# Attention on eight cores: one PSUM bank moved from the scores to the transposes, and value products that wait group by group

## The edit

The transposes get a third bank: groups now turn over banks 6, 7 and 3. The scores turn over banks 0 to 2 in place of 0 to 3. A transpose now waits for the last reader of its bank on both VectorE and ScalarE, since with three banks the two engines alternate on each bank, and the token of a copy is stored by its engine. The value products wait for the copy of their own group, where before the first one waited for the last copies of both engines.

```diff
-    ps_trs = [ps[6].ap(), ps[7].ap()]
+    ps_trs = [ps[6].ap(), ps[7].ap(), ps[3].ap()]
...
             pe.wait(tok_norm_t[j])
+            grp_ev = {}
             for grp in range(nb):
-                bank = 6 + grp % 2
-                tbank = ps_trs[grp % 2]
+                bank = (6, 7, 3)[grp % 3]
+                tbank = ps_trs[grp % 3]
                 pe.wait(br[bank])
+                pe.wait(br_se[bank])
                 for t4 in range(4):
...
-                br[bank] = eng.tok()
-            tok_pT = ve.tok()
-            tok_pT_se = se.tok()
+                if grp % 2 == 0:
+                    br[bank] = eng.tok()
+                else:
+                    br_se[bank] = eng.tok()
+                grp_ev[grp] = (eng.tok())
             tok_pT_buf[tb_] = pe.tok()
...
-            pe.wait(tok_pT)
-            pe.wait(tok_pT_se)
             pe.wait(tok_v_ev)
             pe.wait(br[av_bank])
             for kc in range(4 * nb):
+                pe.wait(grp_ev[kc // 4])
                 pe.op(lambda tt, kc=kc, av_bank=av_bank, nb=nb: tt.matmul(
...
-            scb[j] = [(rb + i) % 4 for i in range(nb)]
-            rb = (rb + nb) % 4
+            scb[j] = [(rb + i) % 3 for i in range(nb)]
+            rb = (rb + nb) % 3
```

## What the kernel has to compute

```python
q = _rmsnorm(x @ wq_a, q_a_ln_w) @ wq_b          # 16 heads of 128 + 64 (rope)
kv = _rmsnorm(compressed_kv, kv_a_ln_w) @ wkv_b  # 16 heads of 128 keys + 128 values
scores = jnp.einsum('bqhd,bkhd->bhqk', qf, kf) * softmax_scale
scores = jnp.where(causal[None, None], scores, jnp.finfo(scores.dtype).min)
attn = jax.nn.softmax(scores, axis=-1)
out = jnp.einsum('bhqk,bkhd->bqhd', attn, v)
return out.reshape(b, s, N_HEADS * D_V) @ wo
```

## Baseline

| | before |
|---|---|
| median of 5 runs | 11159.35 us |
| lowest, highest | 10791.67 us, 11711.97 us |
| the profiled execution's own time | 10808.45 us |
| its span in the profile (slowest core) | 10806.9 us |
| TensorE matmul busy, whole span | 8448.5 us (78%) |
| VectorE, ScalarE busy, whole span | 3101.6 us (29%), 1669.7 us (15%) |
| granted TensorE clock, mean of the eight cores | 0.821 to 0.823 |
| score matmuls, L1352 and L1356 | 609.4 us and 593.9 us busy, 1152 each |
| transposes, L1387 | 541.8 us busy, 4608 matmuls |
| value products, L1414 | 522.8 us busy, 4608 matmuls |
| exponentials, L1370 | 785.3 us busy, 1152 |
| copies to `pT`, L1396 (VectorE) and L1400 (ScalarE) | 440.2 us (640 counted with the same shape) and 297.4 us (512) |

### Its profile

One profiled execution on the slowest core, in us unless ns is written; L12 is line 12 of the kernel. 1 busy time (PEld: TensorE's weight loads), 2 busy tenths in 40 slices (PEclk: granted clock), 3 DMA queues, 4 the chain that ended last, 5 costly groups with the idle time before them and its releaser, 6 DMA issues.

```text
span 10806.9 us, 108771 instructions; the slowest of 8 cores (10719.3 to 10806.9 us)
## 1 busy us (share of the span) xinstructions
PE 8448.5 (78%) x41564; PEld 3929.6 (36%) x41564; DVE 3101.6 (29%) x5382; ACT 1669.7 (15%) x3554; POOL 2416.4 (22%) x3246
## 2 busy tenths in 40 slices
PE   3445677777777777774539999999996999999996
PEld 1222334333344333332214444444443444444443
DVE  4433333333333333332331111111213111111114
ACT  0000233333333333330000000000000000000000
POOL 0022000000000000002223444434442444444442
PEclk7666667666677667667769999999997999999998
DMA  3155100000000000006657777777776777777775
GB/s 92 51 82 65 22 7 12 7 7 7 7 7 13 7 7 7 7 9 114 96 121 72 74 71 72 71 69 69 70 70 116 73 73 71 70 74 70 71 73 96
DMA packets 1712234, 585.65 MB, mean 54 GB/s; under 512 B 1638504, under 2 KB 1689832, under 8 KB 1697392
## 3 DMA queue, kind: packets, MB, share of 16 engines
q0 software_dynamic: 1670192, 425.00, 41.6%
q1 hardware_dynamic: 41536, 153.70, 4.1%
HBM read 952.93 MB, written 50.33 MB: 93 GB/s over the span
## 4 chain that ended last, share of the span: by engine, by line
PE 68%; DVE 13%; DMA 8%; issue 5%; POOL 3%; ACT 3%; DVEq 0%; SPq 0%; ACTq 0%; POOLq 0%
PE ps L827 14%; PE ps L833 14%; PE ps L877 10%; PE ps L1414 5%; PE ps L1356 5%; PE ps L1352 5%; POOL arena L79 3%; PE ps L1265 3%; DVE arena L1396 3%; DMA arena<-wed 3%; PE ps L1387 2%; DVE arena L177 2%; PE ps L1018 2%; DMA arena<-wo 1%; PE ps L356 1%
## 5 line engine op out<-in xcount | busy, mean ns | idle before, releaser
L827 PE MATMUL ps<-arena 128*128 128x512 bf16 x7040 | 2682.9, 381 | 19.7 <-DMA arena<-weu 19.0
L833 PE MATMUL ps<-arena 128*128 128x512 bf16 x7040 | 2682.5, 381 | 0.0
L877 PE MATMUL ps<-arena 128*128 128x512 bf16 x7040 | 1568.6, 381 | 186.2 <-DMA arena<-wed 103.7
L877 PEld LDWEIGHTS ps<-arena 128*128 128x128 bf16 x7040 | 676.0, 98 | 1078.7 <-issue 311.2
L847 DVE TENSOR_TENSOR arena<-ps,arena 128x512 bf16<-128x512 f32 x440 | 304.4, 692 | 2616.7 <-ACT arena L841 2616.7
L827 PEld LDWEIGHTS ps<-arena 128*128 128x128 bf16 x7040 | 691.9, 98 | 862.7 <-issue 41.4
L833 PEld LDWEIGHTS ps<-arena 128*128 128x128 bf16 x7040 | 691.7, 98 | 837.3 <-issue 15.8
L1370 ACT ACTIVATE arena<-ps,arena 128x512 bf16<-128x512 f32 x1152 | 785.3, 688 | 1089.6 <-PE ps L1356 857.8
L841 ACT ACTIVATE arena<-ps 128x512 bf16<-128x512 f32 x440 | 262.7, 597 | 4407.8 <-PE ps L833 4407.7
L79 POOL DMA_DIRECT2D arena<-weg x704 | 547.7, 778 | 1260.8 <-PE ps L833 1260.8
L79 POOL DMA_DIRECT2D arena<-wed x768 | 581.2, 771 | 1067.1 <-PE ps L877 1008.3
(11 more groups left out here) (151 smaller groups left out, 6309.0 us busy)
## 6 DMA issues: line engine op xcount, KB each, us to landing
arena<-weg POOLq DMA_DIRECT2D x704, 128.0 KB, 4.5
arena<-weu POOLq DMA_DIRECT2D x704, 128.0 KB, 4.9
arena<-wed POOLq DMA_DIRECT2D x512, 128.0 KB, 3.3
arena<-xb SPq DMA_DIRECT2D x32, 1024.0 KB, 10.3
arena<-xq SPq DMA_DIRECT2D x32, 1024.0 KB, 13.0
arena<-wo POOLq DMA_DIRECT2D x256, 128.0 KB, 4.0
arena<-wqa POOLq DMA_DIRECT2D x192, 128.0 KB, 5.0
arena<-wed POOLq DMA_DIRECT2D x256, 96.0 KB, 3.6
```

Of the source, the lines that this page charges most:

```text
L827: tt.matmul(ps[bg][:, :], wg_sb[:, wb, dc, :], ln2_sb[:, dc, 512 * half:512 * (half + 1)], start=(dc == 0), stop=(dc == 15)),
L833: tt.matmul(ps[bu][:, :], wu_sb[:, wb, dc, :], ln2_sb[:, dc, 512 * half:512 * (half + 1)], start=(dc == 0), stop=(dc == 15)),
L877: wb=wb, nF=nF: tt.matmul(ps[bank][:, :], wd_sb[:, wb, f, :], h_e[:, f, 512 * half:512 * (half + 1)], start=(f == 0), stop=(f == nF - 1)),
```

## Forecast, written ahead of the run

The prediction took TensorE's single order in the attention loop, idle mostly for transpose-bank copies, as the bound. 180 + 140 + 60 = 380 us off 11159 us, rounded up a little for clock, gave 10750 us, range 10350 to 11000 us.

## Measured

The edit saved 6.8% of the run time.

| | before | changed |
|---|---|---|
| median of all runs | 11337.06 us (10 runs) | 10498.68 us (6 runs) |
| lowest, highest | 10791.67, 11711.97 us | 10012.95, 11079.58 us |
| ratio, 95% interval | | 0.9323, 0.922 to 0.9427 |
| core 2, span in the profile | 10806.9 us | 10040.6 us |

The kernel became about 6.8% faster; the time lies inside the predicted range. In many executions of every kernel here, the profiled ones of the changed kernel and of the three experiments among them, the cores of one die had a lower clock, so the ratio counts only executions in which neither die had it, and elsewhere a core, or the median span, of an undisturbed die is compared.

A forecast was written before the change was run, and what follows sets the result against it.

The forecast's parts named there:

- The loop is bound by TensorE's one order, and its waits are for the copies: Attention loop over query tiles: TensorE does everything in one order, idling mostly for copies that empty transpose banks, 482 us.
- Of 238 us of waiting before the value products, 180 go when they wait by group: Value products: the last copy runs behind products of earlier groups, covered from three or four groups on; about 180 us go.
- A third bank takes 140 us of the 244 us before the transposes: Transposes: a third bank lets them run one group further ahead of the copies; 140 of 244 us go.
- The higher clock is worth 60 us, in some of the value products: Value products in the attention loop: a denser TensorE may run some at the higher clock, counted as 60 us.
- Three score banks bring 1.92 us against a hold of 1.67 us, hence no wait: Scores: blocks start every 0.64 us, three banks give 1.92 us against 1.67 us held; next to no wait, 0.25 us spare.
- The feared 430 us: Slower side: exponentials fall behind, 480 score blocks each wait 0.9 us for a bank; about 11430 us, chance of slower 0.02.
- The time: 10750 us, 409 us less: Whole kernel: forecast from the 11159 us median, the 380 us sum rounded up a little for more clock.
- the sum of 380 us: TensorE's path: 180 us before value products, 140 us before transposes and 60 us of higher clock.

## Afterwards

### Why the prediction was right, and which term was too small

The main cause of the gain is TensorE's clock. In the attention loop many short idles, none of the copy waits longer than 1.3 us, went with a granted clock of 0.68 over the stage; with fewer of them it was 0.83, and the stage fell from 3697 to 2934 us on the same core. Of these 763 us, 277 are waits that went, and 486 are time in which TensorE was busy with the same matmuls. By an estimate, some 50 of the 486 us come from runs of matmuls that are no longer interrupted (eight transposes in a row took 0.62 us, two separate groups of four 0.38 us each, and the copy waits became 378 fewer); the other 430 or so are matmuls issued at the higher level more often. That idling sets the clock, and that the clock alone can be worth so much, was shown by putting useless matmuls where TensorE had waited, with every wait kept in the program: the clock of the stage was 0.90, and the kernel took 468 us less on the same die, though the added matmuls alone took 481 us.

- *The loop is bound by TensorE's one order, and its waits are for the copies.* Right. All of the gain lies in this stage, and VectorE and ScalarE did the same work in it.
- *Of 238 us of waiting before the value products, 180 go when they wait by group.* Right. 66.7 us were left, which is 172 us less; with a fifth wait, 21.7 us for ScalarE's copy held up by an exponential, 193 us.
- *A third bank takes 140 us of the 244 us before the transposes.* Right for the bank by itself, where 136 us went (245.6 to 110.1 us on the same core). In the whole change only 84 us went (243.9 to 160.3 us): at a higher clock TensorE reaches its next wait for a copy earlier and waits longer. Where the waits by group were put in alone, the wait before the transposes even rose, to 280.1 us.
- *The higher clock is worth 60 us, in some of the value products.* The direction was right and the size wrong by a factor of about seven: some 430 us, an estimate, of 486 us less busy time. This is the term that failed. The prediction gave the clock to some value products alone, and these alone took 143 us less (522.8 to 379.9 us busy). But scores and transposes gained as well, the transposes 133 us (541.8 to 408.9 us busy). The mean score matmul fell from 529 to 449 ns. Its two durations in the traces are 0.39 us and about 0.61 us, so by these means the share at the lower level fell from (529 - 390) / 220 = 63% to 27%, an estimate. A score block starts every 1.10 us at the lower level (4566.75 to 4567.85 in the timeline of before) and every 0.64 us at the higher, which makes 1152 x 0.46 x 0.36 = 191 us for the scores alone, an estimate. The room for it could be read in the trace before the change: 28 value products took 3.15 us, and the mean clock of the stage was 0.68 against 0.94 in the later stages.
- *Three score banks bring 1.92 us against a hold of 1.67 us, hence no wait.* Right. A bank taken at 4047.38 was read out at 4049.05 and taken again at 4049.31, and score matmuls idled 0.1 us in all. The feared 430 us did not come.
- *The time: 10750 us, 409 us less.* The range held the median (10498.68 us), but with luck: the ratio of 0.9323 is a gain of about 755 us at 11159 us, nearly twice the forecast, and puts the time at 10404 us, close to the lower end of 10350 us. Against the sum of 380 us (320 of waits, 60 of clock) the stage gained 763: the waits brought 43 us less than counted (277 for 320), the busy time of the matmuls 426 us more (486 for 60).

The Trainium skill ("TensorE: Matmul & The Clock Gate", section "A second HAM failure mode: psum-queue depth-cycling") tells of a kernel in which TensorE's short idles, while it turned over PSUM banks, made its clock swing between the two levels and cost throughput. This case agrees: with a third bank alone, and nothing else changed, the stage's clock rose from 0.69 to 0.73 on the same core, and the matmuls became shorter (scores 528 to 514 ns, value products 305 to 279 ns).

Both parts count. With the waits by group alone the kernel was 442 us shorter, with the banks alone 289 us, 731 us in sum; with both it was 778 us shorter (median of die 0), so the two gains do not overlap.

What stays open: the kernel with the useless matmuls gained 508 us in the attention stage on one core but only 432 us in its whole span there; the stages behind it took 71 us longer (5974 us in place of 5903 us), at the same mean clock of 0.93. They differ by 50 us between two cores of the kernel before (5903 us on core 0, 5953 us on core 2), so much of this may be no effect of the change; no run looked for the reason.

### What to carry to other kernels

Where a stage's granted clock is well below that of the kernel's dense stages, price a wait on TensorE's path by more than its own length: here 277 us of waits brought 763 us, because all matmuls around them ran faster. Wait for what the next matmul reads and not for the last of its batch, and give a scarce bank to the chain whose round trip is longer than its turns; whether the other chain can spare it is read from one block's hold against the next use of its bank. Useless matmuls put in the place of the waits are a quick way to learn whether a stage is held up by its clock: here the kernel got 468 us faster with them.

### What the hardware showed that was not expected

TensorE can finish sooner with more to do: 21504 matmuls in the stage took 3180 us, 16256 took 3688 us, since the granted clock went from 0.69 to 0.90. Long pauses were not needed to lower it. In the tile of seven blocks shown of before, the granted clock was 1.00 from 4568 to 4574 us and 0.50 from 4575 to 4581 us; ahead of the fall TensorE waited 0.99, 0.37 and 0.19 us for copies of the transposes. The fall came before the wait of 1.05 us: the four transposes at 4576.14 already took 0.59 us, those at 4573.31 only 0.38 us.

A faster TensorE shows more waiting for the same copies: 110.1 us before the transposes with the third bank alone, 160.3 us with the waits by group added, while the kernel got faster. Two tiles in the trace of the kernel before show why: the third and fourth group of transposes waited 0.57 and 0.17 us in a tile at the lower level (at 4046.18 and 4046.94 us), and 0.99 and 0.37 us at the higher (at 4066.43 and 4067.18 us). A wait's sum in a trace is thus no fixed stock from which to subtract.
